# Four tap projections summed in PSUM in place of a depthwise convolution on VectorE, and a gate copy that moves from ScalarE to VectorE

### What is the reference?

```python
xz = x @ W_in                                   # 128 -> 2 * 256
xs, z = xz[..., :d_inner], xz[..., d_inner:]
xc = conv_general_dilated(xs.T, conv_w, window_strides=(1,), padding=[(K - 1, 0)],
                          feature_group_count=d_inner)   # K = 4 taps per channel, causal
xs = silu(xc.T + conv_b)
dt = softplus(xs @ W_dt + b_dt)
Bs = xs @ W_x
h = h * exp(-A * dt) + Bs                       # a scan over the tokens, 16 states per channel
y = (sum(h) + D * xs) * silu(z)
out = y @ W_out
```

### Which lines change?

The weights of the scan branch are multiplied once, in the setup, by each of the four taps (`wxs_s`). In a row, TensorE then multiplies the transposed input, shifted by 0 to 3 tokens, by these four weights and sums in PSUM; ScalarE reads the sum with the bias and applies silu, in four pieces, before the silu of the gate branch. The gate branch is projected first, and VectorE copies it out. The transposed input gets three zero columns in front. TensorE waits for the four pieces before it transposes the slots of layer D into the same banks. Besides, the two selection tiles shrink from 128 equal columns per entry to one, which the matmuls read as a broadcast; the output tile `YX` of the scan no longer starts behind three columns; and the taps are loaded as a broadcast to all partitions.

```diff
...
-        sel_bs = sb("sel_bs", [3 * NS, NS, P], bf16)
+        sel_gate = sb("sel_gate", [3 * E, E], bf16)
+        sel_bs = sb("sel_bs", [3 * NS, NS], bf16)
         first = sb("first", [P, E])
...
-        cw_s = sb("cw_s", [P, ND, TAPS])
+        wxs_s = sb("wxs_s", [P, TAPS, DI])
...
-        XT2 = sb("XT2", [P, T])
+        XT2P = sb("XT2P", [P, TAPS - 1 + T])
+        XT2 = XT2P[:, TAPS - 1:]
...
-        XS = sb("XS", [P, ND, TAPS - 1 + T])
-        YX = XS[:, :, TAPS - 1:]
+        YX = sb("YX", [P, ND, T])
         ZS = sb("ZS", [P, ND, T])
+        cw_bc = ZS[:, 0, :].rearrange("p (c k) -> p c k", k=TAPS)
...
-                (win_s[:, :], w_in), (cw_s[:, :, :], conv_w.rearrange("(n p) o k -> p n (o k)", p=P)),
+                (win_s[:, :], w_in),
+                (flat(cw_bc), conv_w.rearrange("c o k -> (c o k)").partition_broadcast(P)),
...
             for tile, count in ((sel_gate, E), (sel_bs, NS)):
-                const(g.memset(tile[:, :, :], 0.0))
+                const(g.memset(tile[:, :], 0.0))
                 for p3 in range(3):
-                    const(g.affine_select(out=tile[:, :, :], in_=tile[:, :, :], compare_op=ALU.not_equal,
-                                          fill=1.0, base=-p3 * count, pattern=[[-1, count], [0, P]],
+                    const(g.affine_select(out=tile[:, :], in_=tile[:, :], compare_op=ALU.not_equal,
+                                          fill=1.0, base=-p3 * count, pattern=[[-1, count]],
                                           channel_multiplier=1))
...
-            const(g.memset(XS[:, :, 0:TAPS - 1], 0.0))
+            const(g.memset(XT2P[:, 0:TAPS - 1], 0.0))
...
-                elif what == "c_conv":
-                    for k in range(2 * NC_):
-                        act.wait_ge(sems["z_in_ps_done"], raised("z_in_ps_done", b, k + 1))
-                        s.activation(ZS[:, k // NC_, k % NC_ * CH:(k % NC_ + 1) * CH],
-                                     PS[:, in_bank(k), :], ACT.Copy)\
-                            .then_inc(sems["zs_done"], 1)
                 elif what == "c_silu":
-                    act.wait_ge(sems["zs_done"], raised("zs_done", b, 4))
+                    for k in range(ND * NC_):
+                        act.wait_ge(sems["xc_ps_done"], raised("xc_ps_done", b, k + 1))
+                        d, h = k // NC_, k % NC_
+                        s.activation(XA[:, d, h * CH:(h + 1) * CH], PS[:, in_bank(k), :], ACT.Silu,
+                                     bias=cb_s[:, d:d + 1]).then_inc(sems["xa_done"], 1)
                     s.activation(ZS[:, :, :], ZS[:, :, :], ACT.Silu).then_inc(sems["silz_done"], 1)
-                    for d in range(ND):
-                        act.wait_ge(sems["conv_done"], raised("conv_done", b, d + 1))
-                        s.activation(XA[:, d, :], XA[:, d, :], ACT.Silu).then_inc(sems["xa_done"], 1)
...
+                for k in range(TAPS):
+                    ins = v.tensor_tensor(out=wxs_s[:, k, :], in0=win_s[:, 0:DI], in1=cw_bc[:, :, k], op=ALU.mult)
+                ins.then_inc(setup_v, 1)
...
                         .then_inc(sems["g3_done"], 1)
                 elif what == "c_in":
 
-                    for d in range(ND):
-                        for h in range(NC_):
-                            dve.wait_ge(sems["xs_ps_done"], raised("xs_ps_done", b, NC_ * d + h + 1))
-                            v.tensor_copy(XS[:, d, TAPS - 1 + h * CH:TAPS - 1 + (h + 1) * CH],
-                                          PS[:, in_bank(NC_ * d + h), :]).then_inc(sems["xs_done"], 1)
-                elif what == "c_conv":
-                    for d in range(ND):
-                        dve.wait_ge(sems["xs_done"], raised("xs_done", b, ND * NC_))
-                        step(v.tensor_scalar(XA[:, d, :], XS[:, d, 0:T], cw_s[:, d, 0:1], cb_s[:, d:d + 1],
-                                             ALU.mult, ALU.add), "vC", b)
-                        for k in range(1, TAPS):
-                            ins = v.scalar_tensor_tensor(out=XA[:, d, :], in0=XS[:, d, k:k + T],
-                                                         scalar=cw_s[:, d, k:k + 1], in1=XA[:, d, :],
-                                                         op0=ALU.mult, op1=ALU.add)
-                            if k < TAPS - 1:
-                                step(ins, "vC", b)
-                            else:
-                                ins.then_inc(sems["conv_done"], 1)
+                    for k in range(ND * NC_):
+                        dve.wait_ge(sems["z_in_ps_done"], raised("z_in_ps_done", b, k + 1))
+                        v.tensor_copy(ZS[:, k // NC_, k % NC_ * CH:(k % NC_ + 1) * CH], PS[:, in_bank(k), :])\
+                            .then_inc(sems["zs_done"], 1)
...
-                m.matmul(PS[:, GATE, :], sel_gate[:, e, :], g3T[:, h * CH:(h + 1) * CH],
+                m.matmul(PS[:, GATE, :], sel_gate[:, e:e + 1].to_broadcast([3 * E, P]), g3T[:, h * CH:(h + 1) * CH],
                          start=True, stop=True).then_inc(sems["gate_ps_done"], 1)
...
-                    ins = m.matmul(PS[:, SPR + 2 * (k % 2) + h, :], sel_bs[:, k % NS, :],
+                    ins = m.matmul(PS[:, SPR + 2 * (k % 2) + h, :], sel_bs[:, k % NS:k % NS + 1].to_broadcast([3 * NS, P]),
                                    bs3T[:, h * CH:(h + 1) * CH], start=True, stop=True)
...
-                    pe.wait_ge(setup_v, 9)
+                    pe.wait_ge(setup_v, 10)
...
                 elif what == "c_in":
                     pe.wait_ge(sems["x2T_done"], raised("x2T_done", b, 2))
-                    for what_in, first_d, done in (("xs", 0, "xs_ps_done"), ("z", ND, "z_in_ps_done")):
-                        for k in range(ND * NC_):
-                            if what_in == "xs" and k == 2:
-                                need_rows(pe, "put_done", b)
-                            if what_in == "z":
-                                pe.wait_ge(sems["xs_done"], raised("xs_done", b, k + 1))
-                            d, h = first_d + k // NC_, k % NC_
-                            m.matmul(PS[:, in_bank(k), :], win_s[:, d * P:(d + 1) * P],
-                                     XT2[:, h * CH:(h + 1) * CH], start=True, stop=True)\
-                                .then_inc(sems[done], 1)
-                    pe.wait_ge(sems["zs_done"], raised("zs_done", b, 4))
+                    for k in range(ND * NC_):
+                        if k == 2:
+                            need_rows(pe, "put_done", b)
+                        d, h = ND + k // NC_, k % NC_
+                        m.matmul(PS[:, in_bank(k), :], win_s[:, d * P:(d + 1) * P], XT2[:, h * CH:(h + 1) * CH],
+                                 start=True, stop=True).then_inc(sems["z_in_ps_done"], 1)
+                    for k in range(ND * NC_):
+                        pe.wait_ge(sems["zs_done"], raised("zs_done", b, k + 1))
+                        d, h = k // NC_, k % NC_
+                        for tap in range(TAPS):
+                            ins = m.matmul(PS[:, in_bank(k), :], wxs_s[:, tap, d * P:(d + 1) * P],
+                                           XT2P[:, h * CH + tap:h * CH + tap + CH],
+                                           start=(tap == 0), stop=(tap == TAPS - 1))
+                        ins.then_inc(sems["xc_ps_done"], 1)
...
-                    pe.wait_ge(sems["xa_done"], raised("xa_done", b, ND))
+                    pe.wait_ge(sems["xa_done"], raised("xa_done", b, ND * NC_))
...
                 elif what == "d_slots_turn":
+                    if b + 1 < NB if isinstance(b, int) else True:
+                        pe.wait_ge(sems["xa_done"], raised("xa_done", b + 1, ND * NC_))
                     turn(b, XD, 4, "xdT_ps_done", "slots_loaded", 16)
...
```

More of the change, by code:

```diff
@@ L82, in build_layer_stack @@
         before = sb("before", [P, P], bf16)
-        sel_gate = sb("sel_gate", [3 * E, E, P], bf16)
-        sel_bs = sb("sel_bs", [3 * NS, NS, P], bf16)
+        sel_gate = sb("sel_gate", [3 * E, E], bf16)
+        sel_bs = sb("sel_bs", [3 * NS, NS], bf16)
         first = sb("first", [P, E])
@@ L121, in build_layer_stack @@
         XT1 = sb("XT1", [P, T])
-        XT2 = sb("XT2", [P, T])
+        XT2P = sb("XT2P", [P, TAPS - 1 + T])
+        XT2 = XT2P[:, TAPS - 1:]
         XDT = XT1[:, 0:SLOTS]
-        SQA = XT2[:, :].rearrange("p (n h) -> p n h", n=NT)
+        SQA = XT2.rearrange("p (n h) -> p n h", n=NT)
         OT = SQ[:, :, :].rearrange("p (c r) h -> p c (r h)", c=NC_)
@@ L209, in build_layer_stack @@
             ("x_loaded", 16), ("out_stored", 16),
-            ("vA", 7), ("vB", 22), ("vC", 12), ("vD", 18),
+            ("vA", 7), ("vB", 22), ("vC", 6), ("vD", 18),
             ("aA", 8), ("aB", 1), ("aC", 3), ("aD", 1),
@@ L222, in build_layer_stack @@
             ("hg_done", NJ), ("oB_acc_done", NJ), ("oT_done", 2), ("oB_ps_done", 2), ("yB_done", 1),
```

(6 more changed lines are left out.)

### What does the profiler show before the change?

One profiled execution on the slowest core, in us unless ns is written; L12 is line 12 of the kernel. 1 busy time (PEld: TensorE's weight loads), 2 busy tenths in 40 slices (PEclk: granted clock), 3 DMA queues, 4 the chain that ended last, 5 costly groups with the idle time before them and its releaser, 6 DMA issues.

```text
span 1883.6 us, 17995 instructions
## 1 busy us (share of the span) xinstructions
PE 1425.1 (76%) x5036; PEld 704.1 (37%) x5036; DVE 1412.6 (75%) x2594; ACT 995.9 (53%) x1304; POOL 645.1 (34%) x407
## 2 busy tenths in 40 slices
PE   2388698878886988878885988878886889776723
PEld 1333522363223822354223822353224722452223
DVE  3546889858998589867998589867997589638921
ACT  2534656464657456475647456474647456355312
POOL 3000045224551245214551245214551246224321
PEclk9689779886998879986998879986997869786666
DMA  6000000010000100001000100001000100010001
GB/s 187 12 1 0 12 1 1 1 33 23 12 1 22 34 1 11 0 22 34 11 0 22 33 1 11 0 25 30 11 0 11 33 0 12 1 39 6 11 22 34
DMA packets 53321, 33.86 MB, mean 18 GB/s; under 512 B 7145, under 2 KB 50072, under 8 KB 53248
## 3 DMA queue, kind: packets, MB, share of 16 engines
q1 hardware_dynamic: 49152, 25.05, 4.8%
q0 software_dynamic: 4096, 8.05, 1.5%
HBM read 20.32 MB, written 13.11 MB: 18 GB/s over the span
## 4 chain that ended last, share of the span: by engine, by line
issue 37%; PE 32%; DVE 18%; POOL 5%; ACT 4%; DMA 3%; DVEq 1%; POOLq 0%; ACTq 0%
PE PS L1143 8%; PE PS L1164 5%; PE PS L1255 3%; PE PS L1172 3%; PE PS L1329 3%; PE PS L1337 3%; DVE hidden L925 2%; POOL slot_x L508 2%; PE PS L1127 2%; DVE bst L747 2%; DVE X L759 2%; PE PS L1151 2%; DMA XD<-slot_x 1%; PE PS L1185 1%; POOL XS L485 1%
## 5 line engine op out<-in xcount | busy, mean ns | idle before, releaser
L844 DVE TENSOR_TENSOR_SCAN wide<-wide,PS 128x1024 f32<-128x1024 f32 x256 | 584.4, 2283 | 30.5 <-ACT wide L576 19.8
L485 POOL TENSOR_TENSOR XS<-XS,wide 128x1024 f32<-128x1024 f32 x210 | 419.1, 1996 | 332.9 <-DVE clear_of L856 332.9
L1143 PE MATMUL PS<-XT,w1b_s 128*128 128x512 f32 x512 | 329.2, 729 | 0.0
L592 ACT ACTIVATE hidden<-PS,b_s 128x512 f32<-128x512 f32 x256 | 174.6, 682 | 267.3 <-DVE hidden L925 153.7
L576 ACT ACTIVATE wide<-DT,nega 128x1024 f32<-128x1024 f32 x256 | 289.7, 1138 | 34.8 <-DVE wide L844 33.6
L1164 PE MATMUL PS<-hidden,w2b_s 128*128 128x512 f32 x512 | 292.2, 658 | 11.4 <-DVE hidden L925 11.4
L925 DVE TENSOR_TENSOR hidden<-hidden,PS 128x512 f32<-128x512 f32 x256 | 170.1, 667 | 53.9 <-PE PS L1151 51.6
L1172 PE MATMUL PS<-bs3T,sel_bs 48*128 48x512 bf16 x512 | 180.2, 443 | 38.2 <-DVE wide L844 28.7
L1164 PEld LDWEIGHTS PS<-hidden,w2b_s 128*128 128x128 f32 x512 | 101.0, 205 | 152.2 <-issue 112.5
L1143 PEld LDWEIGHTS PS<-XT,w1b_s 128*128 128x128 f32 x512 | 87.4, 210 | 122.5 <-issue 89.4
L500 POOL TENSOR_TENSOR DT<-DT,hidden 128x1024 f32<-128x1024 f32 x16 | 37.6, 2356 | 256.3 <-DVE DT L1065 206.1
(11 more groups left out here) (187 smaller groups left out, 2378.7 us busy)
## 6 DMA issues: line engine op xcount, KB each, us to landing
X<-_attn_hidden_states_dram SPq DMA_DIRECT2D x8, 512.0 KB
XD<-slot_x SPq DMA_DIRECT2D x8, 512.0 KB, 4.0
slot_y<-Y SPq DMA_DIRECT2D x8, 512.0 KB, 3.2
out_dram<-Y SPq DMA_DIRECT2D x8, 512.0 KB, 3.2
w1d_s<-in_L_ffn_W_dram SPq DMA_DIRECT2D x1, 2048.0 KB
w2d_s<-in_L_ffn_W_dram SPq DMA_DIRECT2D x8, 256.0 KB
w1b_s<-in_L_ffn_W_dram SPq DMA_DIRECT2D x1, 1024.0 KB
w2b_s<-in_L_ffn_W_dram SPq DMA_DIRECT2D x8, 128.0 KB
```

The costliest lines, as they stand in the source:

```text
L485: g.tensor_tensor(out=YX[:, d, :], in0=first, in1=HS[:, k % N_H, :], op=ALU.add)\
L592: s.activation(HR[:, j % 2, :], PS[:, Z0 + j % 2, :], ACT.Relu, bias=b1_s[:, e, f:f + 1]).then_inc(sems["relu_done"], 1)
L844: v.tensor_tensor_scan(HS[:, k % N_H, :], dA[:, k % N_A, :], flat(PS[:, bank:bank + 2, :]), 0.0, ALU.mult, ALU.add)\
L1143: m.matmul(PS[:, Z0 + j % 2, :], w1b_s[:, e, f * P:(f + 1) * P], XT1[:, h * CH:(h + 1) * CH], start=True, stop=True).then_inc(sems["z_ps_d ...
```

### What were the times without the change?

| | |
|---|---|
| median of three runs | 1885.35 us (1884.17 to 1886.73) |
| the profiled execution | 1885.43 us, span 1883.6 us |
| mean granted TensorE clock | 0.822 |
| PE busy | 1425.1 us (76%) |
| DVE busy | 1412.6 us (75%) |
| ACT busy | 995.9 us (53%) |
| POOL busy | 645.1 us (34%) |
| matmuls of line 1281 (both projections), 128 records | 592 ns median |
| tap operations of line 1053, 48 records | 1285 ns median |

### What happened to the run time?

The edit cost 0.86% of the run time.

The changed kernel takes 1900.85 us (median of four, 1899.23 to 1904.58), the kernel before 1884.89 us: a ratio of 1.0086 (1.0068 to 1.0103). The change makes it slower by 16 us, where 35 us less was forecast.

The account below looks back on a forecast made before the run. It took the slot load, not the convolution, to bound full turns, and the first loads the changed start. Full turns -22, turns -1 and 6 -6, start -9, setup +1.5 gave -35.5 us: 1850 us, between 1836 and 1870.

Parts of the forecast that it names:

- TensorE's wait of 11.6 us for the slots: In a full turn TensorE idles 11.6 us until the slot load ends at 824.09; the tap matmuls would end just inside.
- starts about when it did: In a full turn, the slot transpose would start about when it did before, at a clock that has not fallen.
- The sixteen tap matmuls: On TensorE in a full turn: about 0.9 us each at full clock, about 14 us, from about 808.7 to near 823.
- the rival that the forecast named: Tap matmuls at the lower clock: 28 us, TensorE 13 us late in six turns, about 1945 us; chance of slower 0.08.
- The start: At the start, selection fills nearly vanish from the wait for GpSimd's constants and the first loads bound it: 9 us saved.
- The clock that does not fall: In each full turn, saves about 1.0 us in the transpose, 1.9 in the mix, some 0.7 in the first expert.
- where 3.6 was forecast: Saving in each of six full turns, from transpose, mix and first expert: 3.6 us.
- The turn without slots: Turn -1, with no slot load and VectorE's taps ahead of the powers of layer A: an estimated 5 us saved.
- the six give 27.8 us and not 22: The six full turns together were forecast to save 22 us, at 3.6 us each.

### Why was the prediction wrong?

**The main cause.** The forecast was 1850 us and the kernel took 1900.85. Folding the taps freed VectorE earlier, and the next work in its list, the powers of layer A, moved forward into GpSimd's scatter of the slots. There a multiplication of 2.29 us that was under way held an indirect DMA until it ended. So the scatter, behind which the slots are loaded for TensorE, landed later: 15.3 to 16.4 us behind VectorE's write of the slot indices in a full turn, against 13.4 to 13.7 before. Holding only the powers back until the scatter had landed gave 1862.81 us, 38 us less. The profiled executions of the two differ by 31.6 us between the first slot indices and the last: 21.0 of them stand in the scatter, and 7.5 ahead of the next slot indices, where the granted clock differs. Cutting the same multiplications into eighths, and leaving them where they were, gave 1872.76 us, 28 us less.

**The step that failed.** The forecast let the tap matmuls fill TensorE's wait of 11.6 us for the slots, and went on that the transpose of the slots "starts about when it did". That took the end of the wait, the load of the slots, as fixed; the chain before ran through GpSimd and DMA there and not through VectorE. The forecast did not ask what VectorE would run in the 9.5 us set free, and what that would run into. In turn 2 the transposes started 2.4 us later by the clock of the run (826.48 against 824.09), although the turn's slot indices were only 0.7 us later.

**A step left out.** The forecast said nothing of the sum of the states, which the change moved in memory so that it no longer starts behind three columns. GpSimd's adds into it went from 2.00 to 2.36 us. With only the three columns put back the changed kernel took 1881.50 us, 19 us less; with the powers held back as well, the three columns were worth 10.7 us. Little of that is the adds themselves, which wait for VectorE between one another: with the columns put back, the stretches from the first add of a row to the last shrank by 4.0 us in sum over seven turns. The rest stands in stretches without adds, where TensorE's granted clock differs: one stretch of the same work ahead of the slot indices took 34.1 us at a mean clock of 0.78 in the changed kernel and 30.3 us at 0.90 with the columns put back. How the place of the sum comes to shift the clock is not shown.

**What was right.** The sixteen tap matmuls ran at full clock and filled the wait: in the changed kernel they took 13.90 us in every row but the first (15.7 us), against about 14 forecast. So the rival that the forecast named, taps at the lower clock, did not make the kernel slower; it got slower by a way that the forecast did not name. The start gave 8.57 us against 9, and the two smaller tiles alone took 10.5 us off the kernel before. The clock that does not fall saves what it should once the slots come in time: with the powers held back the transposes took 1.09 us, where they took 1.97 before, and the mix 3.57 us, where it took 5.49.

**The sum, checked.** With both side effects undone (the powers held back, and the sum behind three columns again) the kernel took 1852.14 us, 2 us from the forecast. In the six full turns the transposes then start as far behind the slot indices as before, to within about 0.2 us, and in the three turns from the second on a turn is 3.2 to 3.4 us shorter than before, where 3.6 was forecast; 3.0 to 3.2 of it is gained before the first add of the next row. So the fold and the start did by their mechanism what was forecast. That the total agrees is partly luck. The turn without slots brought about 1 us, not the 5 us estimated: the first slot indices came 10.0 us earlier than before, 9.1 of them from the start. The other three full turns made up for it in the profiled executions, with 5.1 to 6.9 us each, so that the six give 27.8 us and not 22; in the one of 6.9 us the kernel before stood at a mean clock of 0.78 ahead of the next slot indices, and this one at 0.90. 49 us lie between 1852.14 us and the kernel as changed: 29 to 38 of them for the powers beside the scatter, and 11 to 19 for the place of the sum, depending on which is undone first. The two sizes do not simply add (38 and 19 make 57). The granted clock differs with both, and it differs from turn to turn in the changed kernel alone: there the same work between the last add of a row and the next slot indices took 30.0 us in some turns, at a mean clock of 0.90, and 34.1 us in others, at 0.78.

### What carries over to other kernels?

When a change takes work off an engine that is not on the chain, list what that engine will run in the time set free, and look at what runs beside it; here one wait that keeps VectorE idle during the scatter is worth 38 us. Where GpSimd issues indirect DMAs on the chain, long VectorE instructions beside them can cost more than the same work in short ones: 1900.85 us with whole multiplications here, and 1872.76 us with eighths. A diff that moves a tile by a few columns belongs in the forecast too when GpSimd adds into it: an add went from 2.00 to 2.36 us here, and the time by 11 to 19 us.

### What did the runs show of the hardware?

A GpSimd instruction that issues an indirect DMA, begun while a VectorE multiplication was under way, ended 0.85 us after that multiplication, at each of three lengths: in all 18 cases of the changed kernel (1.89 to 2.88 us beside instructions of 2.29 us), in all 34 beside the taps of 1.28 us in the kernel before (1.01 to 1.74 us), and in all 24 beside pieces of 0.42 us (1.00 to 1.16 us). With VectorE idle it took 0.98 us, and beside VectorE's copies out of PSUM 0.98 to 1.03 us, apart from the first of an execution (1.17 us). Two inputs are not needed for the hold: beside the first operation of the taps, which reads one tile and two columns from SBUF, it ended 0.84 us after that operation (6 cases). The Trainium skill, in "SBUF — State Buffer", section "Who interferes with whom", says that a VectorE instruction with two inputs in SBUF contends with a GpSimd instruction that reads SBUF; the trace agrees for the multiplications, which have two such inputs, while the DMAs read their indices from SBUF. The same section says that a probe saw no DMA stalled by a `tensor_tensor`; here one held by a `tensor_tensor` took 1.92 us, and the measurement decides for this form.

GpSimd's add of 128x1024 in fp32 onto a running sum took 2.36 us with the sum in a tile without offset, and 2.00 us with the sum starting three columns (12 bytes) further on, the other input unchanged. The place of the output alone does not do it: in the kernel before, the first add of each sum, which writes to the same place but reads two tiles without offset, took 2.35 us.
